# Edge pairs of a graph-attention layer: a software pipeline shorter by two pairs

**Profiler page.** One profiled execution on the slowest core, in us unless ns is written; L12 is line 12 of the kernel. 1 busy time (PEld: TensorE's weight loads), 2 busy tenths in 40 slices (PEclk: granted clock), 3 DMA queues, 4 the chain that ended last, 5 costly groups with the idle time before them and its releaser, 6 DMA issues.

```text
span 2943.5 us, 55232 instructions
## 1 busy us (share of the span) xinstructions
PE 2785.1 (95%) x18391; PEld 2539.9 (86%) x18391; DVE 2297.8 (78%) x6038; ACT 1793.4 (61%) x3180; POOL 2205.8 (75%) x1687
## 2 busy tenths in 40 slices
PE   4888468999999999999999999999999999999998
PEld 4888347999999999999999999999999999999998
DVE  6988766778777777777777777777778777777776
ACT  4777354666666666666666666666666666666664
POOL 7776756777777777777777777777777777777773
PEclk9999688999999999999999999999999999999999
DMA  5556674555555555555555555555555555555551
GB/s 162 158 159 144 163 225 107 143 140 147 143 147 150 144 151 144 151 149 139 143 148 142 149 151 145 148 145 150 142 143 145 144 146 151 147 148 144 151 133 56
DMA packets 596303, 429.44 MB, mean 146 GB/s; under 512 B 430425, under 2 KB 532991, under 8 KB 596020
## 3 DMA queue, kind: packets, MB, share of 16 engines
q1 hardware_dynamic: 563476, 347.53, 41.1%
q0 software_dynamic: 31424, 77.33, 13.4%
q10 hardware_dynamic: 1120, 1.05, 0.1%
HBM read 247.16 MB, written 178.66 MB: 145 GB/s over the span
## 4 chain that ended last, share of the span: by engine, by line
PE 83%; POOL 1%; DMA 0%; DVE 0%; ACT 0%; issue 0%; SPq 0%; DVEq 0%; POOLq 0%; ACTq 0%
PE ps_f L1471 37%; PE ps_x L1510 9%; PE ps_t L1486 6%; PE ps_t L1488 6%; PE ps_a L1486 6%; PE ps_a L1488 6%; PE ps_t L1487 6%; PE ps_a L1487 6%; DMA arena<-z_rows 0%; ACT arena L871 0%; POOL arena L700 0%; POOL arena L718 0%; DMA arena<-sums,node_rows 0%; DMA z_rows<-arena 0%; POOL zt_lo L738 0%
## 5 line engine op out<-in xcount | busy, mean ns | idle before, releaser
L851 ACT ACTIVATE act_hi<-ps_f,hidden_bias 128x512 fp32r<-128x512 f32 x784 | 537.4, 685 | 924.5 <-PE ps_f L1471 924.4
L1334 DVE TENSOR_TENSOR act_lo<-ps_f,act_hi 128x512 fp32r<-128x512 f32 x784 | 539.0, 688 | 470.3 <-ACT ps_f L852 468.2
L1471 PE MATMUL ps_f<-zt_hi,ffn_hi 128*128 128x512 f32 x1568 | 619.4, 395 | 6.9 <-DVE act_lo L1334 5.3
L1471 PE MATMUL ps_f<-zt_hi,ffn_lo 128*128 128x512 f32 x1568 | 620.9, 396 | 0.0
L1471 PE MATMUL ps_f<-zt_lo,ffn_hi 128*128 128x512 f32 x1568 | 618.8, 395 | 0.0
L852 ACT ACTIVATE ps_f<-ps_f,hidden_bias 128x512 f32<-128x512 f32 x784 | 510.1, 651 | 0.0
L700 POOL DMA_INDIRECT arena<-sums,node_rows x391 | 404.2, 1034 | 111.9 <-issue 84.0
L1486 PE MATMUL ps_a<-ffn_hi,act_hi 128*128 128x256 f32 x1568 | 440.0, 281 | 0.0
L1488 PE MATMUL ps_a<-ffn_hi,act_lo 128*128 128x256 f32 x1568 | 439.4, 280 | 0.0
L1486 PE MATMUL ps_t<-ffn_hi,act_hi 128*128 128x256 f32 x1560 | 438.4, 281 | 0.0
L1487 PE MATMUL ps_a<-ffn_lo,act_hi 128*128 128x256 f32 x1568 | 438.2, 279 | 0.0
(11 more groups left out here) (245 smaller groups left out, 6550.9 us busy)
## 6 DMA issues: line engine op xcount, KB each, us to landing
xb<-in_x SPq DMA_DIRECT2D x97, 512.0 KB, 5.1
z_rows<-arena SPq DMA_DIRECT2D x97, 512.0 KB, 2.9
arena<-z_rows SPq DMA_DIRECT2D x388, 128.0 KB, 2.8
out<-arena SPq DMA_DIRECT2D x97, 512.0 KB, 4.5
h_rows<-h SPq DMA_DIRECT2D x96, 512.0 KB, 3.7
arena<-h_rows SPq DMA_DIRECT2D x384, 128.0 KB, 3.6
msgs<-arena SPq DMA_DIRECT2D x49, 256.0 KB, 2.6
arena<-msgs SPq DMA_DIRECT2D x49, 256.0 KB, 5.9
```

Of the source, the lines that this page charges most:

```text
L851: act.activation(act_hi[:, m % AB, :], ps_f[:, m % 2, :], ACT.Gelu, bias=hidden_bias[:, m:m + 1]).then_inc(act_hi_ready, 1)
L1334: dve.tensor_tensor(act_lo[:, m % AB, :], ps_f[:, m % 2, :], act_hi[:, m % AB, :].bitcast(F32), ALU.subtract).then_inc(act_lo_ready, 1)
L1471: ins = pe.matmul(ps_f[:, m % 2, 0:cols], ffn1[a][:, k, m * P:(m + 1) * P], zt[b][:, i.par, k, 0:cols], start=(j == 0), stop=(j == 3 * KC ...
```

**Old kernel.**

| what | value |
|---|---|
| time, median of 3 (lowest to highest) | 2942.33 us (2938.98 to 2944.57) |
| profiled execution: own time, span | 2945.32 us, 2943.5 us |
| TensorE busy over the span | 2785.1 us (95%) |
| VectorE, ScalarE, GpSimd busy | 2297.8, 1793.4, 2205.8 us |
| mean granted clock of TensorE | 0.98 |
| first slices of 73.6 us, TensorE busy tenths | 4 8 8 8 4 6 8, then 9 |
| the same slices, granted clock in tenths | 9 9 9 9 6 8 8, then 9 |

**Reference program.**

```python
h = relu(layernorm(x))
# _L0_gnn_ref
x_src = (h @ W_src.T).reshape(n, H, C);  x_dst = (h @ W_dst.T).reshape(n, H, C)
alpha = sum(x_src[src] * att_src[etype], -1) + sum(x_dst[dst] * att_dst[etype], -1)
alpha = where(alpha >= 0, alpha, 0.2 * alpha)
a = exp(alpha - segment_max(alpha, dst)[dst])
a = a / segment_sum(a, dst)[dst] * ew[:, None]
out = segment_sum(x_src[src] * a[:, :, None], dst) + bias
h = layernorm(out + h) * ln1_g + ln1_b
ff = gelu(h @ ffn_W1.T + b1) @ ffn_W2.T + b2
return x + layernorm(h + ff) * ln2_g + ln2_b
```

**Patch.** ScalarE takes the relu for pair j+2 (it was j+3) and the square root for pairs j+2 and j+3 (they were j+4 and j+5). In odd steps the relu comes ahead of the copies of pair j, as before; in even steps the square root and the relu come behind those copies. VectorE takes the statistics of pair j+3 (it was j+5) and rstd for pairs j+2 and j+3. The loops of ScalarE and VectorE begin two steps later (at -2 and -3), and some set-up work that was at step -4 goes to step -2. Buffers, gathers and TensorE's program stay as they are.

```diff
@@ scalar engine
                 src = ps_f if j.par == 0 else ps_a
                 if (j + 1).exists(NPAIR):
                     front_hi(act, j + 1)
-                if (j + 3).exists(NPAIR):
-                    front_relu(act, j + 3)
-                if j.n % 2 == 0 and (j + 4).exists(NPAIR):
-                    front_root(act, j.n // 2 + 2)
+                if j.n % 2 == 1 and (j + 2).exists(NPAIR):
+                    front_relu(act, j + 2)
                 if j.exists(NPAIR):
                     act.wait_ge(xs_done, TG * j.n + 2)
                     wait_count(act, msg_made, 2 * (j.n - 1))
...
                     act.wait_ge(xs_done, TG * j.n + TG)
                     act.copy(src_sc[:, 2 * j.n:2 * j.n + 2, :], src[:, :, D:D + SC]).then_inc(xs_out, 1)
+                if j.n % 2 == 0 and (j + 2).exists(NPAIR):
+                    front_root(act, j.n // 2 + 1)
+                    front_relu(act, j + 2)
                 if j.n == 2:
                     ffn_hi()
-            steps(act, pair, -4, NPAIR, *PAIR_LOOP)
+            steps(act, pair, -2, NPAIR, *PAIR_LOOP)
@@ vector engine
                     message(j - 1)
                 if (j + 1).exists(NPAIR):
                     front_lo(dve, j + 1)
-                if (j + 5).exists(NPAIR):
-                    dve.wait_ge(gathered[(j + 5).off % XB], 64 * ((j + 5).before(XB) + 1))
-                    front_stats(dve, j + 5)
-                if j.n == -4:
+                if (j + 3).exists(NPAIR):
+                    dve.wait_ge(gathered[(j + 3).off % XB], 64 * ((j + 3).before(XB) + 1))
+                    front_stats(dve, j + 3)
+                if j.n == -2:
                     dve.wait_ge(line_ch_in, 16)
                     dve.tensor_copy(line_f[0:NCH], line_ch[0:NCH]).then_inc(bounds_step, 1)
                 if j.n == NPAIR - 2:
                     input_stats(Step(0, 0, 4))
-                if j.n % 2 == 0 and (j + 4).exists(NPAIR):
-                    front_rstd(dve, j.n // 2 + 2)
-                if j.n == -4:
+                if j.n % 2 == 0 and (j + 2).exists(NPAIR):
+                    front_rstd(dve, j.n // 2 + 1)
+                if j.n == -2:
...
-            steps(dve, pair, -5, NPAIR, *PAIR_LOOP)
+            steps(dve, pair, -3, NPAIR, *PAIR_LOOP)
```

**Forecast.** No engine was full; a loop through TensorE, ScalarE and VectorE would bound the edge pairs: +2.5 us times 24 even steps, +60 us, less 1 to 2 us of prologue, plus 10 us for the clock: 3010 us, between 2975 and 3060.

**Outcome.** Slower: a run takes 2.9% more time than it did.

The changed kernel takes 3027.58 us (median of 8 runs, 3023.48 to 3031.87) where the kernel before takes 2940.98 us in the same comparison. The ratio is 1.0293, with a 95% interval of 1.0282 to 1.0304: it is slower by 86.6 us.

The account below looks back on a forecast made before the run.

Parts of the forecast that it names:

- The loop: Edge-pair stage, turn of j+2 back to itself: 12.0 us for two pairs, 12.3 with semaphores, was 9.8; +60 us.
- turn and projection of the odd pair: TensorE in the edge-pair stage: turning and projecting one pair takes 4.0 us of each two pairs.
- from the next turn to the square root: Edge-pair stage: turn, copies and VectorE's message, low half and statistics up to the root, about 4.4 us.
- square root to last shift: Even step of the edge-pair stage: from the root to the last shift, 1.35 us.
- relu of four tiles: Even step of the edge-pair stage: the relu that TensorE's next turn needs, 2.1 us.
- what it put on top: Semaphores between engines in the edge-pair stage: they take two pairs from about 12.0 to 12.3 us.
- the slower clock: TensorE, less busy, may see its clock fall more often (granted 0.78 at 13.4 of 20 us busy): 10 us added.
- The copies' place: Even steps: root, rstd and relu of j+2 now come behind the copies of j and statistics of j+3, delaying TensorE.
- The gains: Shorter prologue gives back 1 to 2 us; copies first takes away most of the gap before the projection.
- bubbles in front of the projections: Even steps: projection waits for copies behind the root, 20.4 us in 43 pairs; the new order takes most away.
- The strongest case against: Edge-pair stage: relu early enough, VectorE sets the pitch, only the bubble changes: 2925 us; faster by over 0.2% given 0.08.

**Why the prediction was right: one loop through three engines.**

**The main cause.** In the changed kernel the square root, rstd and the relu of the pair that TensorE turns (transposes) next are all made in the same even step. They come after VectorE's statistics and ScalarE's copies of that step, and these after the projection before. TensorE's turn and projection, VectorE's message, low half and statistics, the root, rstd and the relu so form one closed loop of 13.6 us for two pairs, where two pairs took 9.95 us on average before (the square roots at 84.95 and at 264.08 us lie 18 loops apart). Making the root and rstd one step earlier, in a kernel that was otherwise the changed one with its statistics four pairs ahead, took it from 3018.9 to 2962.7 us. The change took 3027.6 us against 2941.0, a ratio of 1.0293 (1.0282 to 1.0304).

**The loop was priced nearly rightly.** The forecast of 3010 us followed the loop from one turn of TensorE to the next, added up 12.0 to 12.3 us for two pairs at the full clock, and so +60 us. Its terms, and what two traces show (the second is the changed kernel with TensorE's idle stretch filled by useless turns):

| term | forecast | changed kernel | idle stretch filled |
|---|---|---|---|
| turn and projection of the odd pair | 4.0 us | 5.59 us | 4.02 us |
| from the next turn to the square root | 4.4 us | 4.53 us | 4.54 us |
| square root to last shift | 1.35 us | 1.35 us | 1.35 us |
| relu of four tiles | 2.1 us | 2.08 us | 2.08 us |
| two pairs | 12.0 to 12.3 us | 13.6 us | 12.07 us |

The forecast's four terms add up to 11.85 us; what it put on top, to 12.3, is too much, as the measured terms leave less than 0.1 us of the loop for the hand-overs. With a loop of 12.07 us and 9.95 before (the forecast had 9.8), 24 loops give +51 us, not +60.

**The step that was mis-sized is the clock.** The forecast took the slower clock for an occasional event worth 10 us in all. It is a regular one: TensorE waits about 4 us for the relu in each even step, and in the 4.1 us of work behind such a wait the granted clock was 0.58 (full 2.4 GHz before and after, the half level 1.2 GHz for most of it). This adds 1.6 us to the loop (5.59 less 4.0), and in all 19 loops from 107 us on turn and projection took 5.55 to 5.59 us. Filling the idle stretch with about 2.8 us of useless turns took the ratio from 1.0293 down to 1.0200 (1.0183 to 1.0217), so the clock costs about 0.93% or 27 us, and rather more, as it still fell now and then in the filled kernel; by the pitch of most loops, 13.6 less 12.07 over 24 even steps, it is 37 us, an estimate. So the clock was put 17 to 27 us too low and the loop 9 us too high. The two errors partly cancelled, by luck, and the forecast lay 17.6 us low.

The price stood in the trace of the kernel before. There TensorE waited 1.24 us before one turn and 3.97 us before another:

```profile
64.26 1.07 PE L435 MATMUL ps_t<-ident,h 128*128 128x128 f32 x8 [1.24 <-ACT h L426]
73.19 1.94 PE L435 MATMUL ps_t<-ident,h 128*128 128x128 f32 x8 [3.97 <-DVE zt_lo L451]
```

Behind the longer wait the turn took 1.94 us, and the granted clock was 0.50 from 73.2 to 77.3 us. A loop of 12 us with 8 us of work for TensorE has such a wait of 4 us in every turn.

The Trainium skill, in "TensorE: Matmul & The Clock Gate", section "HAM oscillation — how this bites in real kernels", describes a matmul loop in which every wait for DMA throttles the engine again, so that the next burst of work starts cold. The trace agrees in that each wait is paid with slow work. It differs in the start: the wait was for ScalarE, the clock was still full in the first half microsecond of the burst (1.00 from 203.0 to 203.5 us, 0.50 from 204 to 207), and the first turn took 1.45 us, between the 1.03 of full speed and the 1.94 above.

**The copies' place: named as part of the cause, and of no effect alone.** The forecast said that the root and the relu now come behind the copies and behind the statistics. The second binds, but by only 0.20 us. With root and relu put back ahead of the copies the kernel still took 3029.4 us (ratio 1.0282, 1.0265 to 1.0299), and the root waited 2.78 us for the statistics instead of 0.20. With the statistics out of the way instead (four pairs ahead), the root started right behind the copies, and the kernel took 3018.9 us. A kernel with both put right and nothing else was not run. The new order alone, with the old distances, cost 0.37% (2959.9 us, interval of the ratio 1.0023 to 1.0051).

**Which distance costs.** The changed kernel with statistics four pairs ahead, not three, took 3018.9 us (1.0263, 1.0246 to 1.0280): the wait for the statistics is a small part, as the copies end nearly as late. With the root and rstd moved one step earlier as well it took 2962.7 us (1.0085, 1.0062 to 1.0108), and the kernel before with only its relu brought nearer took 2968.4 us (1.0079, 1.0060 to 1.0098). So about 0.8% goes with a relu that starts behind the copies and two pairs ahead, and about 1.8%, 52 us, with root and rstd in the relu's own step. Most of the clock's part lies within the second: with root and rstd a step earlier TensorE idled for 2.25 us, and turn and projection took 4.0 to 4.2 us in 14 of 20 loops, where they had in 4 of 20. The shortest loops, at the full clock, were 11.75 us and 10.38 us long; that makes 33 of the 52 us the loop itself and the other 19 the clock, an estimate.

**The gains were there, and small.** The first projection starts 2.6 us earlier (35.2 for 37.8 us; forecast 1 to 2), for the reason forecast: in the kernel before ScalarE made the high part of the first pair at 33.70 us, behind the second square root at 33.50, in the changed kernel at 30.08. The 20.4 us of bubbles in front of the projections between 80 and 290 us, which the forecast expected the new order to remove, are gone, but inside a loop that something else sets they buy nothing. They are gone with the old order too, once TensorE waits for the relu; the new order alone, with the old distances, took them from 17.5 to 6.4 us between 100 and 260 us, while the waits in front of the turns grew from 5.7 to 22.3. The strongest case against, that VectorE sets the pitch and hides the wait, did not occur: VectorE was busy for 18.4 of 20 us in a steady stretch before and for 16.3 after.

**All of it reached the end.** The edge pairs take 89 us longer from first to last projection, the store of sums behind them comes 82.5 us later, and the end of the profiled execution 80.9 us later. What became of the few us between was not looked into.

**What to carry to other kernels.**

To shorten a software pipeline, write out for each engine what stands in one step, and follow the data around: when a product is made and used in the same step, its whole chain (here statistics, root, rstd, relu) can join the loop of the engine that waits for it, and its latencies are then paid in every turn, though no engine is full. Here one step of distance for root and rstd was worth 52 us, the clock's part included, while the distance of the statistics by itself was worth 9 us (3027.6 less 3018.9). Look for the second longest way through the loop as well, as it bounds what shortening the longest can bring: here it was 0.20 us behind. And compare the wait that the new loop gives to TensorE with the waits in the trace at hand and the clock behind them, and price it for every turn of the loop, not as a chance.

**What was unexpected of the hardware.**

Adding 24 useless turns (2.78 us) to an idle stretch of TensorE made the kernel 27 us faster. Behind idle stretches of 3.92 to 4.25 us the work ran slower in all of 19 loops of the changed kernel (turn and projection 5.55 to 5.59 us), behind stretches of 2.25 us in 6 of 20 loops of the kernel with root and rstd a step earlier (5.5 to 5.6 us, for 4.0 to 4.2 in the others). And in the changed kernel the clock was read as full during the idle stretch itself and fell when the work had begun again (1.00 in 4.0 us without work, 0.58 in the next 4.1 us), so that the loss is to be looked for in the stretch behind the wait, not in the wait.
